# Low halves on VectorE instead of GpSimd, a head with earlier first rows, and another order of the work on every engine

**Trace summary.** The page is one execution under the profiler, slowest core; times in us unless marked ns, Lnnn a source line. Parts: engine busy times, 40 slices in busy tenths (PEclk is TensorE's granted clock), DMA queues, the critical chain, the costliest instruction groups (busy, mean ns, idle before and its releaser), DMA issues.

```text
span 2535.8 us, 85263 instructions
## 1 busy us (share of the span) xinstructions
PE 2461.4 (97%) x26624; PEld 2301.1 (91%) x26624; DVE 2034.1 (80%) x7516; ACT 1599.0 (63%) x5532; POOL 891.8 (35%) x1038
## 2 busy tenths in 40 slices
PE   4899999999999999999999999999999999999996
PEld 4799999999999999999999999999999999999985
DVE  4778878878888788788788788788788788788774
ACT  5466567566566566566666666666666666666653
POOL 0133333333333433433433333333333333333333
PEclk9999999999999999999999999999999999999998
DMA  5777677677677777777777777777777777777762
GB/s 177 214 225 217 201 228 216 201 227 215 204 224 216 206 220 215 211 215 217 212 215 216 214 212 215 217 210 217 217 210 214 221 210 211 224 210 208 222 189 71
DMA packets 373447, 531.45 MB, mean 210 GB/s; under 512 B 107408, under 2 KB 299408, under 8 KB 373392
## 3 DMA queue, kind: packets, MB, share of 16 engines
q1 hardware_dynamic: 372528, 529.96, 70.9%
q10 hardware_dynamic: 864, 0.79, 0.1%
HBM read 304.09 MB, written 226.49 MB: 209 GB/s over the span
## 4 chain that ended last, share of the span: by engine, by line
PE 92%; DMA 3%; SPq 1%; DVE 1%; ACT 1%; issue 1%; POOL 1%; POOLq 0%; DVEq 0%; ACTq 0%
PE ps L973 24%; PE ps L975 23%; PE ps L974 23%; PE ps L1062 8%; PE ps L1081 6%; PE ps L1023 4%; PE ps L1036 4%; DMA probsT<-probs_area 1%; SPq L383 1%; DMA o<-o_area 1%; SPq L325 0%; DMA probs_area<-scored 0%; ACT scored L606 0%; DMA ln<-in_ln 0%; DVE scored L767 0%
## 5 line engine op out<-in xcount | busy, mean ns | idle before, releaser
L973 PE MATMUL ps<-hT_hi,w_lo 128*128 128x256 f32 x2304 | 659.0, 286 | 5.4 <-POOL hT_lo L539 5.1
L975 PE MATMUL ps<-hT_hi,w_hi 128*128 128x256 f32 x2304 | 644.6, 280 | 0.0
L974 PE MATMUL ps<-hT_lo,w_hi 128*128 128x256 f32 x2304 | 644.4, 280 | 0.0
L626 ACT ACTIVATE nT<-ps 128x512 f32<-128x512 f32 x384 | 229.9, 599 | 636.9 <-PE ps L975 635.3
L606 ACT ACTIVATE scored<-scored,neg_max 128x128 f32<-128x128 f32 x1536 | 593.9, 389 | 20.0 <-DVE inv_sum L780 15.1
L973 PEld LDWEIGHTS ps<-hT_hi,w_lo 128*128 128x128 f32 x2304 | 432.9, 188 | 23.0 <-issue 6.5
L974 PEld LDWEIGHTS ps<-hT_lo,w_hi 128*128 128x128 f32 x2304 | 434.0, 188 | 0.4
L975 PEld LDWEIGHTS ps<-hT_hi,w_hi 128*128 128x128 f32 x2304 | 433.2, 188 | 0.0
L756 DVE CUSTOM_DVE_ANT_0 scored<-ps,bias 128x128 f32<-128x128 f32 x1536 | 352.8, 285 | 60.5 <-issue 42.3
L973 PE MATMUL ps<-xT_hi,w_lo 128*128 128x256 f32 x1152 | 344.9, 299 | 31.5 <-POOL xT_lo L507 31.5
L975 PE MATMUL ps<-xT_hi,w_hi 128*128 128x256 f32 x1152 | 326.8, 284 | 0.0
(11 more groups left out here) (97 smaller groups left out, 5575.3 us busy)
## 6 DMA issues: line engine op xcount, KB each, us to landing
probs_area<-scored SPq DMA_DIRECT2D x512, 192.0 KB, 3.1
probsT<-probs_area SPq DMA_DIRECT2D x128, 768.0 KB, 5.2
xT_raw<-in_xT SPq DMA_DIRECT2D x64, 384.0 KB, 5.9
o_area<-turned SPq DMA_DIRECT2D x512, 48.0 KB, 1.7
o<-o_area SPq DMA_DIRECT2D x128, 192.0 KB, 3.1
x_nat<-in_x SPq DMA_DIRECT2D x64, 384.0 KB, 5.9
x1T_area<-turned SPq DMA_DIRECT2D x256, 96.0 KB, 2.6
x1T<-x1T_area SPq DMA_DIRECT2D x64, 384.0 KB, 3.1
```

The costliest lines, as they stand in the source:

```text
L626: nc.scalar.activation(nT[:, p].rearrange("p b s n -> p s b n"), ps[tile][:, :].rearrange("p (s b n) -> p s b n", s=2, b=G), ACT.Identity) ...
L973: nc.tensor.matmul(out_, a_lo, b_hi, start=start, stop=False)
L974: nc.tensor.matmul(out_, a_hi, b_lo, start=False, stop=False)
L975: return nc.tensor.matmul(out_, a_hi, b_hi, start=False, stop=stop)
```

**Starting point.**

| what | before |
|---|---|
| time, median of 3 runs | 2534.44 us (2534.28 to 2536.55) |
| time of the profiled execution | 2537.5 us |
| its span | 2535.8 us |
| PE (TensorE matmul) busy | 2461.4 us, 97% |
| PEld (weight load) busy | 2301.1 us, 91% |
| DVE (VectorE) busy | 2034.1 us, 80% |
| ACT (ScalarE) busy | 1599.0 us, 63% |
| POOL (GpSimd) busy | 891.8 us, 35% |
| largest waits of PE: for `xT_lo` from GpSimd | 31.5 us in 4 waits, the longest 24.0 us |
| for `probsT` from a DMA | 12.2 us in 6 waits |
| PE busy in 180 to 2400 us of the span | all of it |

**Computes.**

```python
# block 0: masked attention with 12 heads of 32
q, k, v = x @ Wq + bq, x @ Wk + bk, x @ Wv + bv          # per head
s = q @ k.T / sqrt(32) + beta * adj
p = softmax(where(adj > 0, s, -9e15))
x1 = layernorm(x + p @ v)
# block 1: two layers on h, with h = x1 at first
for l in range(2):
    left, right = h @ W_left[l].T, h @ W_right[l].T
    u = (h @ left.T / sqrt(384)) on and above the diagonal of adj, (h @ right.T / sqrt(384)) where the transposed upper part of adj is
    e = exp(u) * adj
    att = e / (sum(e, rows) + 1e-10)
    h = relu(layer_norm(att @ (h @ W_lin[l].T + b_lin[l])) * ln_a[l] + ln_b[l])
out = layernorm(x1 + h)
```

**Patch.** VectorE makes the low halves of x, x1 and h1 in place of GpSimd, h1 in two pieces by graph, and the high half of h1 is copied from the finished `relu` instead of by a second `Relu`. GpSimd, VectorE and ScalarE wait for the constants of the last load only at the operations that read them. The first group's x is split, both halves, ahead of the low halves of the first weights. TensorE does 12 matmuls on a tile of zeros before its first real one. All engines have another order in `body`, and the PSUM banks are handed on in another order.

```diff
 NBANKS = 8
+WARM = 12
 
 
 Events = namedtuple("Events", "sem per_group")
@@ -43,18 +44,16 @@
 
 
 BANK_TILES = [
-    [Tile("scores", (1,), 1), Tile("scores", (0,), 0)],
+    [Tile("scores", (1,), 1), Tile("ctx", (1, 0), 5), Tile("qk", (2,), 0), Tile("scores", (0,), 0)],
+    [Tile("scores", (1,), 1), Tile("n", (0, 2), 3), Tile("scores", (0,), 0)],
+    [Tile("n", (1, 1), 5), Tile("scores", (1,), 1), Tile("hlin", (1, 1), 5), Tile("qk", (1,), 0),
+     Tile("scores", (0,), 0)],
     [Tile("scores", (1,), 1), Tile("ctx", (1, 1), 5), Tile("scores", (0,), 0)],
-    [Tile("scores", (1,), 1), Tile("qk", (2,), 0), Tile("scores", (0,), 0)],
-    [Tile("scores", (1,), 1), Tile("ctx", (1, 0), 5), Tile("scores", (0,), 0)],
-    [Tile("hlin", (1, 0), 5), Tile("qk", (0,), 0), Tile("hlin", (0, 1), 3), Tile("ctx", (0, 1), 3), Tile("v",
-     (1,), 0)],
-    [Tile("n", (0, 2), 3), Tile("hlin", (0, 0), 3), Tile("n", (1, 0), 4), Tile("n", (1, 2), 4), Tile("u",
-     (1,), 4)],
-    [Tile("n", (0, 1), 3), Tile("hlin", (1, 1), 5), Tile("u", (0,), 3), Tile("ctx", (0, 0), 3), Tile("oT",
-     (1,), 1)],
-    [Tile("n", (0, 0), 3), Tile("qk", (1,), 0), Tile("oT", (0,), 1), Tile("n", (1, 1), 4), Tile("v", (0,),
-     0)],
+    [Tile("hlin", (1, 0), 5), Tile("oT", (0,), 1), Tile("n", (1, 0), 4)],
+    [Tile("ctx", (0, 1), 4), Tile("oT", (1,), 2), Tile("v", (1,), 1), Tile("hlin", (0, 1), 3)],
+    [Tile("n", (1, 2), 5), Tile("u", (1,), 5), Tile("n", (0, 1), 3), Tile("qk", (0,), 0), Tile("u", (0,), 3),
+     Tile("v", (0,), 0)],
+    [Tile("n", (0, 0), 3), Tile("hlin", (0, 0), 3), Tile("ctx", (0, 0), 3)],
 ]
...
+            nc.gpsimd.memset(rolled[:], 0.0).then_inc(zeros_set, 1)
...
-            pool.wait_ge(consts_loaded, 48)
-
-            def split_x(g):
...
-            def x1T_low(g, b):
...
-            def h1_low(g):
...
-                if not g.first:
+                if g.first:
+                    pool.wait_ge(consts_loaded, 48)
+                else:
                     pool.wait_ge(stored.sem, g.value(stored, 0))
...
             def body(ahead, now, behind, leaving, last, past, gone):
-                if leaving: x1T_low(leaving, 0)
+                if leaving: gates(leaving, 0)
                 if last: std1_power(last, 0)
-                if leaving: x1T_low(leaving, 1)
-                if ahead: split_x(ahead)
+                if past: gates(past, 1)
                 if gone: rstd2_power(gone)
-                if leaving: gates(leaving, 0)
                 if behind: rstd0_power(behind)
-                if last: gates(last, 1)
-                if last: h1_low(last)
                 if past: std1_power(past, 1)
                 if past: affine(past, 0)
                 if past: affine(past, 1)
...
-            def h1_high(g):
+            def relu_h1(g):
                 act.wait_ge(yT_moved.sem, g.value(yT_moved, 16))
-
                 if g.first:
                     act.wait_ge(consts_loaded, 48)
-                else:
-                    act.wait_ge(u_done[1].sem, g.value(u_done[1], 0))
-                    act.wait_ge(hlin_done[1].sem, g.value(hlin_done[1], 0))
                 for f in range(FB):
-                    nc.scalar.activation(hT_hi[1][:, f].rearrange("p (b a q) -> p a b q", b=G, a=NQ),
-                                         h1T[:, :, :, f], ACT.Relu, bias=ln0[:, 1, f:f + 1],
-                                         scale=ln0[:, 0, f:f + 1]).then_inc(h1T_hi_ready.sem, 1)
-
-            def relu_h1(g):
-                for f in range(FB):
-                    act.wait_ge(h1T_hi_ready.sem, g.value(h1T_hi_ready, f + 1))
                     last = nc.scalar.activation(h1T[:, :, :, f], h1T[:, :, :, f], ACT.Relu,
                                                 bias=ln0[:, 1, f:f + 1], scale=ln0[:, 0, f:f + 1])
                 last.then_inc(h1T_ready.sem, 1)
 
+            def h1_high(g):
+                act.wait_ge(h1T_ready.sem, g.value(h1T_ready, 1))
+
+                if not g.first:
+                    act.wait_ge(u_done[1].sem, g.value(u_done[1], 0))
+                    act.wait_ge(hlin_done[1].sem, g.value(hlin_done[1], 0))
+                for b in range(G):
+                    cols = slice(b * N, (b + 1) * N)
+                    nc.scalar.activation(hT_hi[1][:, :, cols].rearrange("p f (a q) -> p a f q", q=SQ), h1T[:, :, b],
+                                         ACT.Identity).then_inc(h1T_hi_ready.sem, 1)
+
             def body(ahead, now, behind, leaving, last, past, gone):
-                if past: relu_h1(past)
-                if now: copy_qk(now, 1)
-                if now: more_weights(now, 1)
-                if gone: make_z(gone, 1, 0)
-                if gone: make_z(gone, 1, 1)
-                if now: copy_qk(now, 2)
-                if now: more_weights(now, 2)
-                if last: exp_gates(last, 0)
                 if past: copy_n(past, 1, 0)
-                if past: copy_n(past, 1, 1)
-                if leaving: x1T_high(leaving, 0)
                 if last: make_z(last, 0, 0)
                 if last: make_z(last, 0, 1)
-                if leaving: x1T_high(leaving, 1)
+                if past: copy_n(past, 1, 1)
                 if past: copy_n(past, 1, 2)
                 if now: exp_scores(now, 0, 0)
                 if now: exp_scores(now, 0, 1)
                 if now: exp_scores(now, 0, 2)
+                if past: exp_gates(past, 1)
                 if leaving: copy_n(leaving, 0, 0)
                 if leaving: copy_n(leaving, 0, 1)
-                if past: exp_gates(past, 1)
-                if leaving: copy_n(leaving, 0, 2)
                 if now: exp_scores(now, 1, 0)
                 if now: exp_scores(now, 1, 1)
+                if now: exp_scores(now, 1, 2)
+                if past: make_z(past, 1, 0)
                 if ahead: copy_qk(ahead, 0)
                 if ahead: more_weights(ahead, 0)
-                if now: exp_scores(now, 1, 2)
+                if past: make_z(past, 1, 1)
+                if leaving: copy_n(leaving, 0, 2)
+                if last: relu_h1(last)
+                if ahead: copy_qk(ahead, 1)
+                if ahead: more_weights(ahead, 1)
+                if ahead: copy_qk(ahead, 2)
+                if ahead: more_weights(ahead, 2)
                 if last: h1_high(last)
+                if leaving: exp_gates(leaving, 0)
+                if behind: x1T_high(behind, 0)
+                if behind: x1T_high(behind, 1)
 
...
@@ -709,14 +684,11 @@
 
             def more_weights(g, part):
                 if g.first:
-                    w_low((CHUNKS_QK, CHUNKS1)[part], (CHUNKS1, CHUNKS)[part])
+                    w_low((0, CHUNKS1)[part], (CHUNKS1, CHUNKS)[part])
                     if part == 0:
                         dve.wait_ge(consts0_loaded, 48)
                         nc.vector.tensor_scalar(bqk[:, 0], bqk[:, 0], Q_SCALE, None, ALU.mult).then_inc(bq_scaled, 1)
-                    else:
-                        dve.wait_ge(consts_loaded, 48)
-
-            w_low(0, CHUNKS_QK)
+
...
             def split_x(g):
...
+
+            def low_x(g):
+                dve.wait_ge(xT_hi_ready.sem, g.value(xT_hi_ready, 1))
+                if not g.first:
+                    dve.wait_ge(qk_done.sem, g.value(qk_done, 0))
+                    dve.wait_ge(v_done.sem, g.value(v_done, 0))
+                nc.vector.tensor_tensor(xT_lo[:], xT_raw[:], xT_hi[:].bitcast(F32), ALU.subtract) \
+                    .then_inc(xT_split.sem, 1)
...
+            def x1T_low(g, b):
+                dve.wait_ge(x1T_hi_ready.sem, g.value(x1T_hi_ready, b + 1))
...
+            def h1_low(g, b):
+                dve.wait_ge(h1T_hi_ready.sem, g.value(h1T_hi_ready, b + 1))
+                cols = slice(b * N, (b + 1) * N)
+                nc.vector.tensor_tensor(hT_lo[1][:, :, cols].rearrange("p f (a q) -> p a f q", q=SQ), h1T[:, :, b],
+                                        hT_hi[1][:, :, cols].rearrange("p f (a q) -> p a f q", q=SQ).bitcast(F32),
+                                        ALU.subtract).then_inc(h1T_split.sem, 1)
...
             def copy_hlin(g, l, b):
                 tile, = banks_of("hlin", (l, b))
                 dve.wait_ge(hlin_done[l].sem, g.value(hlin_done[l], b + 1))
+                if g.first:
+                    dve.wait_ge(consts_loaded, 48)
...
             def body(ahead, now, behind, leaving, last, past, gone):
-                if now: bias_scores(now, 0, 2)
                 if now: copy_v(now, 0)
+                if leaving: x1T_low(leaving, 0)
+                if last: sum_rows(last, 0, 0)
+                if last: sum_rows(last, 0, 1)
+                if leaving: x1T_low(leaving, 1)
+                if gone: add_x1(gone, 0)
+                if last: z_stats(last, 0)
                 if behind: scale_o(behind, 0)
+                if gone: add_x1(gone, 1)
+                if gone: norm2(gone)
+                if behind: turn_o(behind, 1)
+                if now: bias_scores(now, 1, 0)
```

(117 more changed lines are left out.)

**Forecast.** The prediction took TensorE to bound the steady part, at about 38.2 us a step. Its terms summed as 2534 - 10 (head) - 19 (order on TensorE) - 3 (h1's chain) = 2502 us, range 2482 to 2526.

**Outcome.** Run time went down by 0.72%.

The changed kernel takes 2516.78 us (median of 4 runs, 2516.62 to 2518.71), against 2534.62 us before (2534.28 to 2536.55). The ratio is 0.9928, 95% interval 0.9915 to 0.994: 17.8 us less.

The account below looks back on a forecast made before the run.

Parts of the forecast that it names:

- the head: Start of the kernel: x split before six weight chunks, TensorE can start at about 13 us; 10 us gained.
- h1's chain: Fill and drain: it loses some 2 us of GpSimd time and one pass of ReLU; 3 us together.
- What bounds the kernel: Steady part: TensorE sets the step of about 38.2 us, VectorE reaches 34.4 us; moving low halves gives nothing there.
- a resumption saved per step: TensorE's steps: dense work resumes after contexts twice, not three times; 0.30 us over some 62 steps, 19 us.
- the next links follow closely: Start of the kernel: work after TensorE's earlier start at about 13 us comes soon behind; 10 us counted.
- The rival, that VectorE hands over late: Steady part: TensorE waits 1 us in each of 62 steps, about 30 us lost, 2564 us; slower had chance 0.09.

**Why the prediction was right in its direction, and too high in its gain.**

The forecast was 2502 us, by 10 us at the head, 19 us from the order on TensorE and 3 us from h1's chain. Measured were 2516.78 us, 17.8 us less than before.

**What bounds the kernel: right.** TensorE is busy for all of the 1000 us from 300 us on, before and after. VectorE was forecast at 34.4 us of a step; it has 904.13 us in 1000, 34.3 us of 37.99. It did not become the limit.

**The main cause is the order of the work on TensorE, not the move of the low halves.** A step, from the matmuls of `make_u` of layer 0 to the same ones of the next group, went from 38.187 to 37.987 us. That is 11.4 us over 57 steps, the largest of the three parts of the 20.9 us between the two profiled executions; 7.0 us came ahead of these steps and 2.5 us behind them. With the five low halves back on GpSimd and all else as changed, the step stayed at 37.987 us and the kernel took 2519.3 us. With a linear projection (`make_hlin`) put between one pair of context matmuls (`att` by `hlin`) and the N projection (`make_n`, 256 columns) that the change puts behind it, and nothing else, the step rose to 38.05 us and the kernel to 2523.0 us.

**The step of the prediction that failed: a resumption saved per step (19 us forecast, 11.4 us measured, by another mechanism).** The first dense matmul behind a context starts its successor 0.30 us late, and the forecast counted this as the price of a switch, paid three times a step before and twice after. It is part of the context itself. A single context takes 0.36 us to the next start and 0.30 us behind it; a pair takes 1.00 us and 0.30 us. That is 0.65 us for each, alone or in a pair, and four of them take 2.6 us before and after. A pair in the trace of before shows it too: it takes 1.00 us to the next start, and the matmul behind it 0.47 us instead of 0.17.

```profile
1024.70 1.46 PE L1081 MATMUL ps<-hlin,att 128*128 128x386 f32 x4
1025.70 0.63 PE L973 MATMUL ps<-w_hi,xT_lo 128*128 128x384 f32 x1
1026.17 0.34 PE L974 MATMUL ps<-w_lo,xT_hi 128*128 128x384 f32 x1
1026.35 0.34 PE L975 MATMUL ps<-w_hi,xT_hi 128*128 128x384 f32 x1
```

That the order gave more than half of these 19 us all the same was luck: the saving that the forecast counted does not exist, and the one that came was not in it.

What the order gave instead: one pair of contexts is now followed directly by two N projections and another by one, and the matmuls of these three start every 0.1133 us, where all others of 256 columns on x1 or h1 take 0.1178 us (from 300 to 2300 us). With 50 such intervals, 50 x 0.0045 = 0.23 us covers the 0.20 us of the step; the four contexts take 0.02 us more than before. In the run with the linear projection behind one pair, the third N projection went back to 0.118 us, and the two behind the other pair kept 0.113 us.

Why these matmuls are faster stays open. In the order of before, an N projection moved directly behind a pair of contexts kept 0.1178 us, and the kernel took 2536.5 us, no less than before. In the fill of the kernel before, two N projections ran at 0.1133 us with no context directly ahead of them. With the low halves on GpSimd, in three steps (at 292, 330 and 368 us) the same N projections behind the same pair, in the same PSUM banks, ran slow. From the timeline of that run, first a fast step, then a slow one, twelve intervals of each (1.36 and 1.42 us):

```profile
254.37 0.28 PE L975 MATMUL ps<-hT_lo,w_hi 128*128 128x256 f32 x1
...
255.73 0.28 PE L975 MATMUL ps<-hT_lo,w_hi 128*128 128x256 f32 x1
...
329.83 0.30 PEld L1082 LDWEIGHTS ps<-hlin,att 128*128 128x128 f32 x2 [0.36 <-issue]
...
330.70 0.28 PE L975 MATMUL ps<-hT_lo,w_hi 128*128 128x256 f32 x1
...
332.12 0.28 PE L975 MATMUL ps<-hT_lo,w_hi 128*128 128x256 f32 x1
```

In the slow step the weight loads of the second context came 0.36 us after those of the first, and not back to back. That points to how far the weight loads run ahead of the matmuls, but the moved N projection in the order of before was slow with its weight loads back to back, so it is not shown. The Trainium skill (TensorE: Matmul & The Clock Gate, "Step-by-step: what each phase is for") says that TensorE can pull weight loads ahead of matmuls that still run. The trace agrees that they overlap: loads are busy 94% of a steady stretch in which matmuls are busy 100%. No run here ties the two rates to it.

**The head: the right cause, over-counted (10 us forecast; 6.3, 7.0 or 9.1 us measured, by what is compared).** In the kernel before, GpSimd's first low half waited 18.73 us for constants that it doesn't read. Without the wait the first real matmul comes 13.4 us earlier, at 10.56 us and not at 23.97. With the wait put back (and the low halves on GpSimd) the kernel took 2525.5 us, 6.3 us more than with the low halves on GpSimd alone; in the traces of these two the first of the 57 steps comes 9.1 us later. The 7.0 us are the lead of the changed kernel over the one before at that step. Such leads are from one trace of each kernel and not firm: with two lines of TensorE's order exchanged in the kernel before, that step already began at 212.7 us instead of 215.2. The rest is lost on the way: the adjacency lands at 22.0 us, hardly earlier than before (22.3 us), twelve weight chunks are then split until 28.45 us, and the first scores get their bias at 28.37 us and not at 36.17 us, 7.8 us earlier. The forecast's step that the next links follow closely is the one that failed. What the 12 matmuls on zeros give was not tried apart. The first real matmuls start every 0.12 us, where the first 20 of before start every 0.21 us; but then TensorE stands idle from 17.2 to 21.3 us, and from 20.8 to 34.4 us the granted clock is 0.50 (1.2 GHz), where before it was 1.00 (2.4 GHz) from 28.3 to 41.9 us.

**The chain of h1 in fill and drain: not shown (3 us forecast).** From the last of the 57 steps to the end it takes 141.4 us and not 144.0, 2.5 us less. With the low halves on GpSimd this gain is gone (144.2 us), but it is gone as well with the low halves on VectorE and only a linear projection moved (144.3 us). So no run ties the 2.5 us to h1's chain or to VectorE.

**The rival, that VectorE hands over late: did not come.** After the change the view of waits lists none of TensorE between 300 and 2300 us, and VectorE ends the `att` that a context pair needs 0.6 us or more ahead of the pair's first weight load. How near it is shows in the run with linear projections behind both pairs: one of the two moves let the first weight load of a pair start only 0.07 us behind the end of `att`, a new wait of 0.30 us in every step, and the kernel took 2559.3 us.

**What to carry to other kernels.**

Before a late start behind an operation is counted as a price of switching, measure the operation alone and in a pair: if two cost twice as much, there is no switch to save. Where one engine is busy all the time, as TensorE here, work taken off another engine did not change the step (37.987 us either way); the order and the rate on the busy engine did, and one event per step in the chain shows that to a thousandth of a microsecond. The two ends of a trace move with small changes: one exchange of two lines of TensorE's order moved the head by 2.5 us, another one the tail by 2.9 us, so a gain of that size there needs a run of its own before it is put down to a cause. A wait that is removed is worth only what the next late arrival leaves of it: here 6.3 us of 13.4 us.

**What the hardware showed beyond that.**

An operation of VectorE with two operands in SBUF can wait for GpSimd. In the changed kernel the product of `att` (128x256) takes 0.42 us alone and 1.15 us when it starts while GpSimd works on `res`. The timeline after, first GpSimd, then VectorE:

```profile
1012.56 1.02 POOL L528 TENSOR_TENSOR res<-y,ln 128x384 f32<-128x384 f32 x1
...
1012.71 1.15 DVE L837 TENSOR_TENSOR att<-u,adj 128x256 f32<-128x256 f32 x1
...
1030.65 0.42 DVE L837 TENSOR_TENSOR att<-u,adj 128x256 f32<-128x256 f32 x1
```

It ends at 1013.86 us, 0.28 us behind the end of the GpSimd operation. From 300 to 2300 us all 52 of these products that start while GpSimd works take 1.15 to 1.17 us and end 0.28 us behind it, and all 53 others take 0.41 to 0.42 us. The Trainium skill (GPSIMD Engine Reference, "1. Specifications") says that GpSimd shares its SBUF interfaces with VectorE and names contention for operations with two SBUF inputs; the trace agrees. It fits what VectorE's busy time did when the low halves went back to GpSimd. They take VectorE 0.96 + 4 x 0.55 = 3.2 us a step, 83 us in 1000, but its busy time fell only from 904 to 894 us, since others of its operations became longer: the product of `o` and `inv_sum` took 1.85 us in one place of each step instead of 0.56. Not every GpSimd operation holds it: in its other place it started while GpSimd worked on `std` (128x2), and took 0.56 us.
